# The last norm of a vision tower as pieces of the tower's last layer

### What is the reference?

```python
for i in range(DEPTH):                      # 4 layers, 64 images, 197 tokens of 128
    y = layernorm(h, ln1_w[i], ln1_b[i])
    ...
    h = h + (o @ proj_w[i] + proj_b[i])
    y = layernorm(h, ln2_w[i], ln2_b[i])
    y = gelu(y @ fc1_w[i] + fc1_b[i])
    h = h + (y @ fc2_w[i] + fc2_b[i])
return layernorm(h, norm_w, norm_b)         # (x - mu) * rsqrt(var + EPS) * w + b
```

### Which lines change?

The norm of a tile is done in the steps of the last layer: statistics on VectorE (slots 3 and 4), deviations on GpSimd (slot 5), the normalised values on ScalarE (slots 9 and 10), weight and bias on GpSimd (slots 10 and 11), each two steps behind the tile's scores. The norm stage is removed; the sync queue stores the class token's row at the end of the tower. Semaphores, buffers and the dispatch of the pieces are left out below.

```diff
--- before.py
+++ after.py
...
     8: [("oraw", 0, 1), ("max", 0, 3)],
+    9: [("nz", -2, 0)],
+    10: [("nz", -2, 1)],
     11: [("norm2", -1, 1)],
...
     1: [("f2", -2, 0)],
     2: [("split", 1, 0), ("split", 1, 1)],
-    3: [("o", -1, 3)],
-    4: [("v", 1, 0)],
+    3: [("o", -1, 3), ("nstats", -2, 0)],
+    4: [("v", 1, 0), ("nstats", -2, 1)],
...
     3: [("max", 0, 2), ("low", 1, 2)],
     4: [("max", 0, 3)],
+    5: [("ndev", -2, 0)],
+    10: [("nscale", -2, 0)],
+    11: [("nshift", -2, 0)],
     13: [("low", 1, 3), ("rstd2", -1, 0)],
...
+        last = lambda n: n - (NT - NG)
+        nrows = lambda t: t.rearrange("p j c d -> p (j c) d")
+        nrow = lambda k: wb[:, k:k + 1, :].to_broadcast([C, 2 * G, DIM])
...
+            sp.wait_ge(n_added, NG)
+            sp.dma_start(h[C - 1:C, :, 1, :], cls_in).then_inc(cls_stored, 16)
+            sp.wait_ge(cls_stored, 16)
...
+            def normalise_last(n, a):
+                upto(act, n_shift_done, last(n) + 1)
+                upto(act, n_added, last(n))
+                for j in (2 * a, 2 * a + 1):
+                    for c in range(2):
+                        zz = A.activation(n_z[:, j, c, :], h[:, img(n) + j, c, :], ACT.Identity,
+                                          scale=n_rstd[:, j, c:c + 1], bias=n_shift[:, j, c:c + 1])
+                zz.then_inc(n_z_done, 1)
...
+            def statistics_last(n, a):
+                taken(dve, "f2", n, a)
+                for j in (2 * a, 2 * a + 1):
+                    for c in range(2):
+                        V.bn_stats(n_stats[:, j, c, :], h[:, img(n) + j, c, :]).then_inc(n_stats_done, 1)
+
+            def aggregate_last(n):
+                upto(dve, n_stats_done, 2 * G * (last(n) + 1))
+                upto(dve, n_shift_done, last(n))
+                for j in range(G):
+                    for c in range(2):
+                        agg = V.bn_aggr(n_mv[:, j, c, :], n_stats[:, j, c, :])
+                agg.then_inc(n_mv_done, 1)
...
+            def deviations_last(n):
+                k = last(n)
+                upto(pool, n_mv_done, k + 1)
+                upto(pool, n_z_done, 2 * k)
+                P.tensor_scalar(n_rstd[:], n_mv[:, :, :, 1], EPS, None, ALU.add).then_inc(n_veps_done, 1)
+                P.tensor_scalar(n_nmean[:], n_mv[:, :, :, 0], -1.0, None, ALU.mult).then_inc(n_nmean_done, 1)
+                upto(pool, n_veps_done, k + 1)
+                P.tensor_tensor(n_rstd[:], n_rstd[:], neghalf[:], ALU.pow).then_inc(n_rstd_done, 1)
+                upto(pool, n_nmean_done, k + 1)
+                upto(pool, n_rstd_done, k + 1)
+                P.tensor_tensor(n_shift[:], n_nmean[:], n_rstd[:], ALU.mult).then_inc(n_shift_done, 1)
+
+            def scale_last(n):
+                if last(n) == 0:
+                    upto(pool, norm_loaded, 16)
+                upto(pool, n_z_done, 2 * last(n) + 2)
+                P.tensor_tensor(nrows(n_z[:]), nrows(n_z[:]), nrow(0), ALU.mult).then_inc(n_scaled, 1)
+
+            def shift_last(n):
+                upto(pool, n_scaled, last(n) + 1)
+                P.tensor_tensor(nrows(h[:, img(n):img(n) + G]), nrows(n_z[:]), nrow(1), ALU.add).then_inc(n_added, 1)
...
-def build_norm(nc, B, normw_in, cls_in, h):
-
-    with ExitStack() as ctx:
...
-                build_tower(nc, c2, B, DEPTH, x_in, base_in, convw_in, layer_in, h, ident)
-            build_norm(nc, B, normw_in, cls_in, h)
+                build_tower(nc, c2, B, DEPTH, x_in, base_in, convw_in, layer_in, normw_in, cls_in, h, ident)
             build_attention(nc, B, attw_in, h, ident, tokens)
```

More of the change, by code:

```diff
@@ L119, with build_tower @@
 }
-def build_tower(nc, ctx, B, DEPTH, x_in, base_in, convw_in, layer_in, h, ident):
+def build_tower(nc, ctx, B, DEPTH, x_in, base_in, convw_in, layer_in, normw_in, cls_in, h, ident):
     NG = B // G
@@ L230, in build_tower @@
         gT = sb("gT", [128, G // 2, 2, 2, W])
+        wb = sb("norm_wb", [C, 2, DIM])
+        n_stats = sb("n_stats", [C, G, 2, 6])
+        n_mv = sb("n_mv", [C, G, 2, 2])
+        n_rstd = sb("n_rstd", [C, G, 2])
+        n_nmean = sb("n_nmean", [C, G, 2])
+        n_shift = sb("n_shift", [C, G, 2])
+        n_z = sb("n_z", [C, G, 2, DIM])
         bank = lambda name, p=128: c2.enter_context(nc.psum_tensor(name, [p, 512], F32))
@@ L266, in build_tower @@
         rsum_done = sem("rsum_done")
+        norm_loaded, cls_stored = sem("norm_loaded"), sem("cls_stored")
+        n_stats_done, n_mv_done, n_veps_done, n_nmean_done, n_rstd_done, n_shift_done, n_z_done, n_scaled, n_added = (
+            sem(f"n_{x}") for x in ("stats_done", "mv_done", "veps_done", "nmean_done", "rstd_done", "shift_done",
+                                    "z_done", "scaled", "added"))
         block = c2.enter_context(nc.Block())
@@ L322, in _ @@
                 load_weights(layer)
+            sp.dma_start(wb[:], normw_in).then_inc(norm_loaded, 16)
             for n in range(-1, NT):
@@ L557, in _ @@
                         normalise(m, 1, a)
+                    elif what == "nz" and last(m) >= 0:
+                        normalise_last(m, a)
                     elif what == "ln1":
@@ L668, in _ @@
                         normalise(m, 1, a)
+                    elif what == "nstats" and last(m) >= 0:
+                        statistics_last(m, a)
+                        if a == 1:
+                            aggregate_last(m)
                     elif what == "split":
@@ L737, in _ @@
                         low(m, a)
+                    elif what == "ndev" and last(m) >= 0:
+                        deviations_last(m)
+                    elif what == "nscale" and last(m) >= 0:
+                        scale_last(m)
+                    elif what == "nshift" and last(m) >= 0:
+                        shift_last(m)
                     elif what == "max":
                         split_max(m, a)
-def build_norm(nc, B, normw_in, cls_in, h):
-    with ExitStack() as ctx:
[L745 to L814, removed]
```

### Where does the old version spend its time?

One profiled execution on the slowest core, in us unless ns is written; L12 is line 12 of the kernel. 1 busy time (PEld: TensorE's weight loads), 2 busy tenths in 40 slices (PEclk: granted clock), 3 DMA queues, 4 the chain that ended last, 5 costly groups with the idle time before them and its releaser, 6 DMA issues. The chain is left out here.

```text
span 7181.5 us, 210912 instructions
## 1 busy us (share of the span) xinstructions
PE 6273.4 (87%) x81086; PEld 4824.9 (67%) x81086; DVE 6340.6 (88%) x22667; ACT 3520.8 (49%) x8023; POOL 2725.7 (38%) x3468
## 2 busy tenths in 40 slices
PE   8899999999999997277777777769999999999999
PEld 8567676676767765155555555547778787778778
DVE  2788888888888886799999999969999999999998
ACT  1577776777767675155555555423333333333332
POOL 0344444444444443344444444423333333333322
PEclk9899999999999998588888888869999999999999
DMA  7222222222222221000000000010000000000000
GB/s 228 69 58 63 64 61 69 58 68 64 57 69 57 64 63 30 2 5 5 5 5 5 5 5 5 5 38 12 12 11 10 12 12 10 12 12 12 10 12 9
DMA packets 294705, 245.52 MB, mean 34 GB/s; under 512 B 36150, under 2 KB 284249, under 8 KB 293372
## 3 DMA queue, kind: packets, MB, share of 16 engines
q1 hardware_dynamic: 293756, 232.82, 11.8%
HBM read 61.50 MB, written 13.04 MB: 10 GB/s over the span
## 5 line engine op out<-in xcount | busy, mean ns | idle before, releaser
L624 DVE TENSOR_REDUCE negmax<-S 99x4 f32<-99x788 f32 x1024 | 997.6, 974 | 277.8 <-PE S L376 270.7
L499 ACT ACTIVATE probs<-ST 99x792 f32<-99x792 f32 x1024 | 849.1, 829 | 484.0 <-PE ST L386 479.1
L1456 PE MATMUL f_IN<-f_zT,f_wd 128*128 128x256 f32 x3200 | 781.1, 395 | 12.2 <-ACT f_act L1575 6.3
L1479 PE MATMUL f_OT<-f_wu,f_act 128*128 128x128 f32 x6400 | 746.4, 278 | 1.6 <-issue 1.6
L1479 PEld LDWEIGHTS f_OT<-f_wu,f_act 128*128 128x128 f32 x6400 | 727.8, 193 | 4.9 <-issue 1.7
L1456 PEld LDWEIGHTS f_IN<-f_zT,f_wd 128*128 128x128 f32 x3200 | 567.3, 191 | 182.0 <-ACT f_act L1575 96.3
L938 PE MATMUL a_SC<-a_kT,a_qm 128*128 128x198 f32 (+1 forms) x1716 | 500.1, 457 | 198.0 <-ACT a_kT L1016 174.7
L1575 ACT ACTIVATE f_act<-f_IN 128x512 f32<-128x512 f32 x800 | 475.6, 596 | 348.7 <-PE f_IN L1456 345.3
L376 PE MATMUL S<-ks,qs 96*99 96x198 bf16 x4096 | 539.7, 254 | 107.8 <-DVE negmax L624 96.1
L1468 PE MATMUL f_AA<-f_hotp,f_hot 64*128 64x32 bf16 x38400 | 555.7, 174 | 76.1 <-DVE f_act L1785 55.1
L1468 PEld LDWEIGHTS f_AA<-f_hotp,f_hot 64*128 64x128 bf16 x38400 | 512.8, 93 | 158.6 <-issue 142.0
(11 more groups left out here) (197 smaller groups left out, 13654.5 us busy)
## 6 DMA issues: line engine op xcount, KB each, us to landing
qs<-parts SPq DMA_DIRECT2D x768, 99.0 KB, 2.2
ks<-parts SPq DMA_DIRECT2D x768, 99.0 KB, 2.3
xbuf<-x_in SPq DMA_DIRECT2D x64, 588.0 KB, 4.6
f_hx<-tokens SPq DMA_DIRECT2D x50, 128.0 KB, 2.2
f_hr<-tokens SPq DMA_DIRECT2D x50, 128.0 KB, 2.4
out<-f_hr SPq DMA_DIRECT2D x50, 128.0 KB, 1.9
qs<-mrows SPq DMA_DIRECT2D x256, 9.3 KB
tokens<-h SPq DMA_DIRECT2D x64, 49.5 KB
```

The source lines that it names most:

```text
L499: A.activation(probs[:, p].rearrange("p h k w -> p h (k w)"), ST[:, :, 0:2 * W], ACT.Exp, scale=float(HD) ** -0.5).then_inc(st_taken, 1)
L624: V.tensor_reduce(negmax[:, j, :, 2 * p:2 * p + 2].rearrange("p q h -> p h q"), S[:, :, 0:2 * W].rearrange("p h (q k) -> p h q k", q=2)[:, ...
L1456: mm = nc.tensor.matmul(IN[k % 2][:, m * STEP:m * STEP + STEP], wd[:, 2 * k + m, :], zT[:, par, :], start=True, stop=True)
L1479: mm = nc.tensor.matmul(OT[:, c * DIM:c * DIM + DIM], act_in[:, par, k, c * TP:c * TP + TP], wu[:, k, :], start=(k == 0), stop=(k == NP - 1))
```

### How fast was the old version?

| what | value |
|---|---|
| time, median of 3 | 7183.9 us (7182.62 to 7186.85) |
| the profiled execution | 7183.34 us, span 7181.5 us |
| busy share of the span: TensorE, VectorE, ScalarE, GpSimd | 87%, 88%, 49%, 38% |
| stretch 2643 to 2686 us (43 us of the steady tower): TensorE, VectorE, ScalarE, GpSimd busy | 40.24, 36.14, 29.87, 19.53 us |
| granted clock of TensorE there; in 2787 to 2846 us, the end of the tower | 1.00; 0.87 |
| stretch 2846 to 2985 us (the norm stage): VectorE, GpSimd busy | 107.22, 59.26 us; TensorE and ScalarE 0 |
| qs loads, issue to landing | 2.2 us |

### Did it help?

Slower: a run takes 1.4% more time than it did.

The kernel after the change took 7288.2 us (median of 4 runs, 7282.1 to 7295.6) against 7185.4 us before (4 runs beside them): ratio 1.0141, 95% interval 1.0129 to 1.0153. It is 103 us slower. The profiled execution took 7295.6 us, the longest of the four, with a span of 7293.8 us.

A forecast was written before the change was run, and what follows sets the result against it. TensorE sets the pace in a steady step, with single buffers towards VectorE and ScalarE. 7184 - 121 (end region) + 183 (13 steps of 13.4, a last of about 9) = 7246 us, range 7200 to 7290.

The forecast's parts named there:

- The gain at the end: Between last add and attention: 149.3 us shrink to some 20; with the drain's delay, the end region gains about 121 us.
- The drain: At the tower's end: GpSimd's scale and shift of tile 62 make tile 63's deviations about 8.5 us late.
- The last step: Last of the 14 lengthened steps, without "low": forecast to cost about 9 us.
- The stall: Full last-layer steps: passes delay the fourth "low", then the sync queue's loads; TensorE stands still some 12.4 us each.
- the hidden one: Same steps: the second norm's deviations, behind the same passes, would cost some 8.5 us, hidden in TensorE's stall.
- The mis-sized term: Each full step: VectorE statistics and a lower clock after each stall, less some recovered waits, add an estimated 1 us.
- the 0.87 of the drain: Granted clock in the drain, which the prediction cited for the lower clock after each stall.

### Why the kernel became slower, and where the prediction was right and wrong

The main cause: GpSimd's two added passes, and the ScalarE pieces that they wait for, stand in GpSimd's order ahead of the last "low", the subtraction that makes the third part of k. The sync queue issues loads in a fixed order, so the rows of maxima for image 3 were held back behind loads that waited for this "low". TensorE stood still 11.5 us in each of 13 steps, ran the next 9.4 us at a granted clock of 0.50 to 0.64, and a step grew from 40.8 to 57.4 us. Only reordering GpSimd's pieces, with no work taken out ("low" ahead of all the added work, the passes behind the second norm's deviations), brought the step to 42.4 us and the kernel to 7090.9 us, a ratio of 0.9854 to the kernel before, where the change had 1.0141.

The forecast was 7246 us, in a range of 7200 to 7290; the 7288.2 measured lie at its upper edge. The path was right, and one term was much too small. Point by point:

- The gain at the end. Forecast: the 149.3 us between the last add and the attention stage shrink to some 20, and the drain gives some 8.5 of that back, which leaves 121. Measured: they shrink to 19.2 us, a gain of 130.1.
- The drain (the tower's last steps, in which the pipeline empties). Forecast: the deviations of the last tile come about 8.5 us late behind the passes of the tile before. Measured: the power of the second norm of the last tile ran at 3063.0, 8.1 us after its aggregate began (3054.9), where before it ran 1.1 us after it (2825.3 to 2826.3): about 7 us of delay. The last step and the drain were forecast to lose 17.5 us together (9 and 8.5). Of the 237 us that the tower became longer, 13 steps of 16.6 make 216, which leaves some 22 for these two.
- The stall. Forecast: 12.4 us per step, through "low", the queue and the rows of maxima, with the second norm's deviations hidden behind it. Measured: 11.48 us, and runs with one link altered bear out each. With the rows of maxima issued ahead of the loads that wait for "low" the wait vanished and the hidden one of 6.4 us took its place (7232.3 us); with the two passes moved behind "low" and the second norm's deviations the wait fell to 1.8 to 3.2 us (7130.4 us); with "low" alone put ahead of the passes it fell as far, and the hidden one stood behind it (7216.5 us); with the second norm's deviations put ahead of the passes and "low" left behind them the wait in the last layer stayed at 11.47 us (that run took 7785.4 us, since its order made "low" late in 50 earlier steps too, where no work had been added).
- The mis-sized term. Forecast: statistics on VectorE and a lower clock after each stall, less recovered waits, come to 1 us together. Measured: 16.6 us of growth less 11.5 of stall are 5.1 us. Of these, 3.6 are the mean price of the matmuls behind the stall at the lower clock (3.0 to 6.0 in single steps), and about 1.6 are the added work (the step of 42.4 us less the old one of 40.8). A step was forecast to grow by 13.4 us and grew by 16.6: this term came out 4.1 us too small, and the stall 0.9 too large, which hid part of the miss. 13 times the difference is 42 us, as much as lies between the forecast and the measured time. That it fits so well is partly luck: in the profiled execution 4 us more in the last step and the drain and 5 us behind the tower come on top, and that execution is 7 us longer than the median. The prediction named the lower clock, but gave for it only the 0.87 of the drain, a mean over 59 us, and worked out no price for the matmuls behind one stall.

In each of the 13 steps the waiting load put TensorE back to its low clock, so that the price came again and again: the granted clock was 0.50 to 0.64 in the 9.4 us behind each wait, and 1.00 in the 13 us from 9.9 us behind it in all steps but one. This is the pattern that the Trainium skill, "TensorE: Matmul & The Clock Gate", section "HAM oscillation — how this bites in real kernels", describes for a kernel that waits for each tile's load; the trace agrees.

What stays open is how the 1.6 us per step divide between VectorE's statistics and ScalarE's pieces; no run took them apart. In the trace of the kernel in the best order (7090.9 us) TensorE waits 0.9 us a step more than before for VectorE's row maxima and 0.6 more for ScalarE's exponentials, which points to both.

### What carries over to other kernels?

Idle time of an engine is not a place for work until one looks at what stands behind that place in the engine's own order: GpSimd is busy for 38% of the span and still had no room between slots 10 and 13, where a short operation fed a queue. Follow a delayed piece through every queue with a fixed order to the engine that sets the pace; here the link was a load that needed nothing of the delayed piece. And price a new stall on TensorE with the clock behind it: 3.6 us on top of 11.5 here.

### What did the runs show of the hardware?

The clock can be low behind short waits too. With the passes late but the added deviations still ahead of "low", TensorE waited 1.8 to 3.2 us in each of 13 steps. In the 9.4 us behind the wait the granted clock was 1.00 in five of them and 0.50 to 0.82 in eight, and waits of the same 1.8 us stand in both groups. In one step with a wait of 1.79 us the matmuls ran at full clock for 2 us and then at the low clock for 3 us. In that kernel the steps vary between 43.6 and 49.8 us.

The power on eight columns takes GpSimd 1.67 us, where a pass over 1024 columns takes 2.34 us. In the old norm stage it took 1.67 us in the first round, with VectorE idle, and 2.60 in the next ones, begun beside a pass of VectorE.
